# The product silu(g)·u in PSUM instead of SBUF until it is split

**Profiler page.** One profiled execution on the slowest core, in us unless ns is written; L12 is line 12 of the kernel. 1 busy time (PEld: TensorE's weight loads), 2 busy tenths in 40 slices (PEclk: granted clock), 3 DMA queues, 4 the chain that ended last, 5 costly groups with the idle time before them and its releaser, 6 DMA issues.

```text
span 1011.1 us, 20062 instructions
## 1 busy us (share of the span) xinstructions
PE 869.5 (86%) x4809; PEld 700.2 (69%) x4809; DVE 772.6 (76%) x1837; ACT 608.4 (60%) x1734; POOL 744.3 (74%) x917
## 2 busy tenths in 40 slices
PE   6888888888579999989999999787887788878875
PEld 4555555555268888878888888676766677767764
DVE  5999999999747777767777767377677766776756
ACT  5877777877446666666666656254455445544533
POOL 4888878888577777677777674477777777777774
PEclk9999999999779999999999999999999999999888
DMA  6655566555258888888888877667787777777765
GB/s 198 233 189 187 200 206 216 187 187 202 64 152 268 270 272 266 259 256 265 272 269 268 262 243 234 234 195 243 226 236 240 229 220 242 240 242 238 236 199 164
DMA packets 139189, 227.71 MB, mean 225 GB/s; under 512 B 15584, under 2 KB 106144, under 8 KB 139168
## 3 DMA queue, kind: packets, MB, share of 16 engines
q1 hardware_dynamic: 114592, 160.33, 45.7%
q0 software_dynamic: 24576, 67.14, 25.0%
HBM read 143.52 MB, written 83.89 MB: 225 GB/s over the span
## 4 chain that ended last, share of the span: by engine, by line
POOL 29%; PE 22%; issue 17%; DMA 5%; DVE 2%; POOLq 0%; ACT 0%; DVEq 0%; SPq 0%; ACTq 0%
POOL work_a L539 24%; PE bank L267 16%; PE bank L978 5%; POOL xn L523 5%; DMA xn<-xn_rows,token_now 4%; DVE work_a L741 1%; DMA slot_rows<-x_in 1%; DMA xn<-xn_rows,token_of 1%; PE bank L940 0%; DVE rec L714 0%; DMA work_a<-slot_rows,slot_now 0%; DVE idx L734 0%; DVE work_a L853 0%; POOLq L67 0%; DVE top L721 0%
## 5 line engine op out<-in xcount | busy, mean ns | idle before, releaser
L539 POOL DMA_INDIRECT work_a<-slot_rows,slot_now x256 | 274.8, 1073 | 103.2 <-issue 82.2
L523 POOL DMA_INDIRECT xn<-xn_rows,token_now x248 | 253.0, 1020 | 84.8 <-issue 77.7
L267 PE MATMUL bank<-xT_hi,sw_hi 128*128 128x512 f32 x256 | 112.3, 439 | 66.9 <-DVE xT_lo L874 65.5
L674 ACT ACTIVATE work_a<-work_a,tok_now 128x256 f32<-128x256 f32 x128 | 66.6, 591 | 168.8 <-DMA work_a<-slot_rows,slot_now 168.8
L853 DVE SCALAR_TENSOR_TENSOR work_a<-work_a,tok_now 128x256 f32<-128x256 f32 x128 | 60.9, 488 | 103.0 <-ACT work_a L674 102.3
L267 PEld LDWEIGHTS bank<-xT_hi,sw_hi 128*128 128x128 f32 x256 | 52.8, 206 | 83.5 <-issue 72.6
L741 DVE TENSOR_SCALAR work_a<-slot_iota,rec 128x512 bf16<-128x512 f16 x256 | 107.7, 480 | 3.6 <-ACT pos_junk L573 3.6
L822 DVE TENSOR_TENSOR work_b<-work_b,bank 128x512 f32<-128x512 f32 x64 | 44.0, 688 | 84.8 <-PE bank L267 47.2
L267 PE MATMUL bank<-xT_hi,w_hi 128*128 128x512 f32 x256 | 108.2, 423 | 0.7 <-issue 0.5
L267 PE MATMUL bank<-xT_lo,sw_hi 128*128 128x512 f32 x256 | 108.2, 423 | 0.0
L267 PE MATMUL bank<-xT_hi,sw_lo 128*128 128x512 f32 x256 | 108.2, 422 | 0.0
(11 more groups left out here) (123 smaller groups left out, 2370.8 us busy)
## 6 DMA issues: line engine op xcount, KB each, us to landing
slot_rows<-x_in SPq DMA_DIRECT2D x64, 512.0 KB
work_a<-in_L_ffn_w_dram SPq DMA_DIRECT2D x192, 128.0 KB, 2.9
x_in<-in_x_dram SPq DMA_DIRECT2D x32, 512.0 KB, 3.8
xn_rows<-xn SPq DMA_DIRECT2D x32, 512.0 KB, 4.6
xn_columns<-work_b SPq DMA_DIRECT2D x32, 512.0 KB, 5.3
xn<-xn_columns SPq DMA_DIRECT2D x32, 512.0 KB, 5.6
res<-in_x_dram SPq DMA_DIRECT2D x32, 512.0 KB, 4.8
out_dram<-res SPq DMA_DIRECT2D x32, 512.0 KB, 3.4
```

The source lines that it names most:

```text
L267: last = pe.matmul(ps, wv, mv_, start=(n == 0), stop=(n == len(products) - 1))
L523: pool.indirect_dma_start(out=rows[q][:, s, :], out_offset=None, in_=xn_dram, in_offset=bass.IndirectOffsetOnAxis(ap=now[:, s:s + 1], axis ...
L539: pool.indirect_dma_start(out=pair_rows[q][:, k, :], out_offset=None, in_=y_dram, in_offset=bass.IndirectOffsetOnAxis(ap=slot_now[q][:, k: ...
L674: act.activation(pair_rows[q][:, TOPK * t, :], pair_rows[q][:, TOPK * t, :], ACT.Identity, bias=tok_now[q][:, 0, t:t + 1], scale=tok_now[q ...
```

**Starting point.**

| | before |
|---|---|
| time, median of 3 | 1014.78 us (1014.3 to 1016.94) |
| span of the profiled execution | 1011.1 us |
| busy: TensorE / VectorE / ScalarE / GpSimd | 869.5 / 772.6 / 608.4 / 744.3 us |
| chain that ended last, shares of the span | GpSimd 29%, TensorE 22%, issue 17%, DMA 5%, VectorE 2% |
| largest lines of that chain | gathers of the last stage 24%, matmul passes 16%, transposes 5%, gathers of the experts 5% |

**Reference program.**

```python
x = x + gnn(layernorm(x), adj, adj, b)      # here: a row maximum per token, plus a bias
x = x + ffn(layernorm(x), ...)

def ffn(x, gate_w, w1, w3, w2, sw1, sw3, sw2):   # E=64 experts, K=2, CAP=512, D=256, H=128
    top_scores, top_idx = top_k(sigmoid(x @ gate_w.T), 2)
    buf = slots of each expert, filled with its tokens          # E x CAP x D
    h = silu(buf @ w1) * (buf @ w3)
    y = h @ w2
    routed = sum over the two experts of a token, weighted by its scores
    shared = silu(x @ sw1) * (x @ sw3) @ sw2                    # hidden size 256
    return shared + routed
```

**Change tried.** The product goes to PSUM. Among the experts it takes the bank of g, which silu has read by then; TensorE's next write to that bank now waits for both halves of the earlier product. In the last stage it takes banks 0 and 1, which held the transposes of the experts and were not used there. These two banks serve both buffers, so VectorE's product waits for the halves of the step before. The product's inputs stay as they were (silu in SBUF, u in PSUM). Its output, and the input of the copy to the high half and of the subtraction, are now in PSUM.

```diff
-        hid = [work_b[q][:, 512:1024] for q in range(2)]
+        hid = [psGU[q][0][:] for q in range(2)]
-        s_hid = [work_b[q][:, 1024:2048].rearrange("p (s t) -> p s t", s=SH) for q in range(2)]
-        psS, psY = [bank[2:4], bank[4:6]], bank[6:8]
+        psH, psS, psY = bank[0:2], [bank[2:4], bank[4:6]], bank[6:8]
 # ScalarE, last stage
-                            act.activation(h_hi[q][:, s], s_hid[q][:, s, :], ACT.Copy).then_inc(sh_hi_done[q], 1)
+                            act.activation(h_hi[q][:, s], psH[s][:], ACT.Copy).then_inc(sh_hi_done[q], 1)
 # VectorE, last stage
-                        wait_reuse(dve, sh_lo_done[q], i, SH)
-                        wait_reuse(dve, sh_hi_done[q], i, SH)
+                        wait_before(dve, sh_lo_done, bb, SH)
+                        wait_before(dve, sh_hi_done, bb, SH)
-                            dve.tensor_tensor(s_hid[q][:, s, :], s_silu[q][:, s, :], psS[s][1][:], ALU.mult)\
+                            dve.tensor_tensor(psH[s][:], s_silu[q][:, s, :], psS[s][1][:], ALU.mult)\
                                 .then_inc(shid_done[q], 1)
-                            dve.tensor_tensor(h_lo[q][:, s], s_hid[q][:, s, :], h_hi[q][:, s].bitcast(F32),
+                            dve.tensor_tensor(h_lo[q][:, s], psH[s][:], h_hi[q][:, s].bitcast(F32),
                                               ALU.subtract).then_inc(sh_lo_done[q], 1)
 # TensorE, experts
-                        wait_reuse(pe, silu_done[q], i, 1)
                         wait_reuse(pe, hid_done[q], i, 1)
+                        wait_reuse(pe, h_hi_done[q], i, 1)
+                        wait_reuse(pe, h_lo_done[q], i, 1)
```

**Forecast.** The prediction took GpSimd's gathers to pace the last stage and TensorE most expert steps. A gain of 11 to 13 us in the last stage plus 1 to 3 us among the experts gave 1001 us, between 993 and 1013.

**After the run.** The edit saved 2.7% of the run time.

The change takes the kernel from 1015.86 to 988.01 us, a ratio of 0.9728 (95% interval 0.9704 to 0.9752). The profiled execution's span falls from 1011.1 to 987.3 us.

What follows compares the result with a forecast made beforehand.

Steps and rivals of the forecast that it cites:

- The mechanism, and its price in the last stage: Last stage: the low-half subtraction no longer holds a gather up, 0.48 us in each of 32 steps, or 15 us.
- What would be given back: Last stage: shorter steps move gathers against VectorE's other two-SBUF-input operations, so 11 to 13 us remain of the 15.
- The experts: the term that was mis-sized: Experts: four gathers lose 0.3 us per expert, but TensorE paces most steps, so only 1 to 3 us gained.
- The new waits and the engines' own durations: TensorE's and VectorE's new waits cost nothing; ScalarE's and VectorE's durations should hardly change.
- The way to the other side: Last stage: gathers start inside the 1.27 us subtraction just ahead, about 0.9 us more per step, 1028 us; slower 0.09.

**Why the prediction had the cause right and the size wrong.**

The main cause of the measured gain is that VectorE's subtraction for the low half of silu(g)·u no longer holds up GpSimd's gathers, once one of its two inputs lies in PSUM. With an extra SBUF copy of the product kept in both kernels, subtracting from SBUF took 1014.16 us and subtracting from PSUM 996.99 us; with only that one operand among the experts exchanged for one in PSUM (and one wait of TensorE added for it), the kernel took 1003.96 us against 1014.55. The prediction failed in two terms of its sum: 2 to 4 us that it took off in the last stage and that were not lost, and, the larger miss, the experts, which it put at 1 to 3 us and which brought about 10.

- **The mechanism, and its price in the last stage.** The prediction read from one step that a gather begun inside this subtraction takes 1.43 us instead of 0.95, once per step, and put that at 0.48 us in each of 32 steps, 15 us. The trace before has 31 such gathers in the last stage with 14.8 us of excess, and none after. This term was right; with the change in the last stage alone the time fell by 14.8 us. The Trainium skill (SBUF — State Buffer, Who interferes with whom) says that a VectorE instruction with two SBUF inputs contends with a GpSimd instruction that reads SBUF. The trace agrees for gathers, whose row numbers lie in SBUF: 1.43 us inside such an instruction against 0.95 outside.
- **What would be given back.** The prediction took 2 to 4 us off, since shorter steps would push other gathers into VectorE's remaining operations with two SBUF inputs. This step failed. Nothing was given back: the last stage went from 356.1 to 339.2 us, 16.9 us, a little more than the subtraction's own 14.8. The excess inside the other operations of that stage moved from one to another, 11.0 to 5.2 us inside the sum into the output tile, 5.4 to 7.7 inside the weighting of the rows and 0.9 to 2.6 inside the subtraction just ahead of the changed one, but did not grow: 17.3 us before, 15.5 after. The 2 to 4 us had been worked out from no row.
- **The experts: the term that was mis-sized.** The prediction saw that a gather there averages 1.02 us, 0.07 above 0.95 (19 us in all), and counted only 1 to 3 us, because most of the chain of waits there ran over TensorE. The change among the experts alone brought 8.4 us, and the stage shortened by 10.4 with the whole change. That TensorE paced most steps was the misreading, and the chain's shares were the wrong thing to price with. Before, four gathers and their gaps took 4 x (1.020 + 0.313) = 5.33 us per expert, more than TensorE's own 5.15 (24 passes in 4.18 us, 8 transposes in 0.97): GpSimd paced this stage, also in steps whose chain lies on TensorE, where the transposes then took 1.20 us and gaps of 0.18 us stood before them. GpSimd paused longer than its usual 0.30 us after only 9 of these gathers, and only 11 of 63 experts followed the one before at TensorE's own 5.15 us (counted up to 5.17). With the change it paused so after 54 gathers, 45 of 63 experts kept TensorE's own time, and TensorE is the limit; in a stretch of 100 us, 450 to 550, it is busy all the time (rows: busy of TensorE, its weight loads, VectorE, ScalarE, GpSimd, then clock, DMA share, GB/s; before, then after).

```profile
450.00:550.00 100.00, 97.86 (x600) 86.39 (x599) 76.41 (x132) 68.21 (x149) 75.99 (x76) 1.00 0.84 269
```

```profile
450.00:550.00 100.00, 100.00 (x621) 89.42 (x621) 78.65 (x138) 69.61 (x156) 73.42 (x78) 1.00 0.87 279
```

  64 x (5.33 - 5.15) = 11.5 us is the estimate that the rows before would have given; the stage shortened by 10.4.
- **A second effect among the experts.** Gathers begun inside the subtraction for the weights' low half, which the change leaves alone, lost 6.8 us before and 1.3 after: once TensorE sets the pace, the gathers begin at other moments of VectorE's step. That this comes with the first effect, and not from ScalarE's shorter copy, is shown by exchanging one operand alone (gathers lost 2.1 us there) and by shortening the copy alone (10.3 us, no gain: 1013.87 us against 1014.55). Where an extra ScalarE copy delayed the low-half subtraction, 48 gathers began inside the weights' subtraction, and the experts took 348.5 us although the low half was subtracted from PSUM; its gathers averaged 1.00 us, but GpSimd paused 14.6 us beyond its usual gaps (9.2 before). So the operand's place alone does not secure the experts' gain: it depends on the timing of the step too.
- **The new waits and the engines' own durations.** Expected to be free, and they were: no wait of TensorE on the halves shows up, the low-half subtraction takes 677 to 683 ns as before (678 to 684), and the product, now written to PSUM, takes 689 to 696 ns instead of 680 to 688.
- **The way to the other side.** The fear was that gathers would start to fall inside the 1.27 us subtraction just ahead, which one escaped by 0.01 us. In most steps nothing changed: before and after, the gather begins 0.01 to 0.02 us after that subtraction's start and takes 0.95 us. The gather in one step before, whose subtraction starts at 851.11 us:

```profile
851.12 0.95 POOL L539 DMA_INDIRECT work_a<-slot_rows,slot_now  x1 [0.30 <-issue]
```

  But in 3 of 31 steps after (1 before) the gather began 0.07 to 0.38 us after the start and took 1.65 to 1.97 us. So the fear came true in kind but in few steps: 1.7 us more in all, where it had been priced at about 0.9 us in every step. Why a gather begun 0.01 us inside is not held was not tested.

**What to carry to other kernels.**

Where gathers issued by GpSimd set the pace, look at when each begins: sort them by VectorE's operation at that moment, and price each operation with two SBUF inputs by the excess of the gathers begun inside it. Moving one of its inputs to PSUM can pay without shortening a single VectorE instruction. And price a stage by the per-item time of each engine (5.33 us of gathers against 5.15 us of TensorE), not by the share that an engine has in the chain of waits: here the chain changed between the two from step to step. Such a sum holds only while nothing else delays either engine, so check it against the time itself.

**What the runs showed of the hardware that was not expected.**

Whether a gather is held is settled by what VectorE runs at the gather's beginning. The 303 gathers of the kernel before that began with VectorE idle or in an operation with at most one SBUF input took 0.95 us on average (0.948), also where an operation with two SBUF inputs started a moment later; timeline of the experts' stage before:

```profile
504.42 0.95 POOL L523 DMA_INDIRECT xn<-xn_rows,token_now  x1 [0.30 <-issue]
504.43 0.71 DVE L826 TENSOR_TENSOR w_lo<-work_a,w_hi 128x512 fp32r<-128x512 f32 x1
...
505.40 0.68 DVE L835 TENSOR_TENSOR h_lo<-work_b,h_hi 128x512 fp32r<-128x512 f32 x1
505.67 1.23 POOL L523 DMA_INDIRECT xn<-xn_rows,token_now  x1 [0.30 <-issue]
```

The first gather overlaps the whole of L826 and takes 0.95 us; the second begins inside L835 and takes 1.23.

A held gather ends a fixed time after the operation that holds it. The kernel before has 138 gathers of over 1.0 us. All but one began inside a VectorE operation with two SBUF inputs, from nine different lines, and ended 0.81 to 0.82 us after that operation's end; so did 73 of 74 in the kernel after. (The one left is the first gather of the program, 1.22 us in every trace.) In the rows above: L835 ends at 506.08, the gather at 506.90. So a held gather loses what is left of the operation at its start, less 0.13 us (0.95 less 0.82): an operation of 0.68 us costs it at most some 0.5 us, one of 1.27 us over 1 us, and a gather begun in the operation's last 0.13 us loses nothing to it. Nor is every early one held: 49 that began in the first 0.1 us of such an operation took 0.94 to 0.96 us, 30 of them 0.01 us after the start of the 1.27 us subtraction.

VectorE is hardly held in turn: L826, begun 0.01 us after a gather, takes 0.71 us against a mean of 0.687. The Trainium skill (SBUF — State Buffer, SBUF: two separate sides) says that whichever of the two starts first has the shared ports for its whole instruction and the other fully blocks. For the gather the trace agrees, as far as it waits for the operation's end. Here a gather of 0.95 us cost VectorE 0.02 us, and no operation with two SBUF inputs took over 0.07 us longer than usual beside one in the kernels before and after, so on that side the measurement differs. Why was not tested.
